# GpSimd's order in the token phase: the two power steps ahead of the scatters, and the first norm ahead of the softmax maximum

## The chip, the cores and the metric

The kernel runs on one core of a Trainium2 chip. The metric is the device time of one execution in microseconds. Five engines run side by side, each through its own instruction queue in order: TensorE (PE in the profile, its weight loads PEld), VectorE (DVE), ScalarE (ACT), GpSimd (POOL) and SyncE (SP, which here only starts DMAs). They meet only at semaphores that one engine counts up and another waits for.

## The reference

The program is a transformer block over 64 sequences of 64 tokens of width 256 (4096 tokens): cross-attention with 16 heads to a context of the same size, and a mixture of 32 experts, 4 of them for each token, with a shared expert. Cut to what matters:

```python
x = x + xattn(layernorm(x), ctx)          # q, k: rms_norm(... + bias) * gain; softmax over 64 keys
h = layernorm(x)
scores = softmax(h @ gate_w.T);  tw, ti = top_k(scores, 4)
rg, ru = h @ Rg.T, h @ Ru.T
y = sum over the 4 experts of  w_e * expert_e(rg, ru)
x = x + y + shared(h)
```

The first `layernorm` needs `rstd1 = (var + eps) ** -0.5`, the rms norms of q and k need `rqk = (mean square + eps) ** -0.5`, and the second `layernorm` needs `rstd2`. GpSimd takes these three powers.

## The kernel before

There are two blocks, one after the other. The first is the **token phase**: 32 tiles of 128 tokens go through a software pipeline of 38 steps, written out by hand for each engine. In step s the norm of tile s is taken, q and k of tile s-1 are made, the scores and softmax of tile s-2, attention output, residual and second norm of tile s-3, the gate of tile s-4, the rows' slots of tile s-5, and the rows of tile s-6 are scattered to the memory of their experts. Steps 8 to 31 are a loop of two steps a round; the first eight and the last six are written out. The second block, the experts and the combination, isn't touched; it starts when the first has ended.

What sets the order is each engine's own list in `body(s, ph)`:

- GpSimd (from line 733). It waits for `rows_done` and `sloti_done` of tile s-6 (VectorE writes `sloti` at the end of step s-1, L804). Then it adds `xrb = xres + bo` of tile s-3 (L748), starts four indirect DMAs (L752, the **scatters**, one for each of the four chosen experts), takes `rstd1` of tile s (L759, after `ln1_ve`, which VectorE gives with L823), `rqk` of tile s-1 (L764, after `msq_done`, which VectorE gives with L888) and `rstd2` of tile s-3 (L768, after `ln2_ve` of L932).
- VectorE (the list of calls from line 995). `norm1_stats`, `norm1_mean` (with q's bias inside) and `k_bias` come first, then `soft_max` (the maximum of the scores, L841), `mean_square` (L888), `o_norm`, `soft` (the subtraction of the maximum, L850), then `norm1` (L831, waits for `rstd1`), `k_norm` (L896, waits for `rqk`), `gate_top`, `residual` (L961, waits for `xrb`), `choose`, `gate_weights`, `norm2` (L970, waits for `rstd2`) and `slot_rows` (L796, L800, L804).
- TensorE takes in each step, among others, the turn of the normed x of the step before (`x_turn`, L458), the turn of q and k (`qk_turn`, needs `k_norm`), the scores (L514) and the attention output. ScalarE copies the results out of PSUM and takes the exponential.

Of the kernel before, what the change touches and what calls it, by code (L numbers as in the profile page):

```python
# [26 lines left out]
ALU = mybir.AluOpType  # L27
# [6 lines left out]
TILES = TOKENS // P  # L34
# [4 lines left out]
EXPERTS, TOPK = 32, 4  # L39
# [16 lines left out]
def live(i, n):  # L56

    return not isinstance(i, int) or 0 <= i < n


def past(i, k):

    return not isinstance(i, int) or i >= k


def landed(i, ring, slot, per=16):

    return (i - slot) * (per // ring) + per
# [24 lines left out]
def build(nc, a):  # L93
    ctx = ExitStack()
    with ctx:
        def sb(name, shape, dt=F32):
            return ctx.enter_context(nc.sbuf_tensor(name, shape, dt))
# [13 lines left out]
        xs_d = nc.dram_tensor("xs_d", [DUMP + SPARE * P, ROW], F32, kind="Internal").ap()  # L111
# [11 lines left out]
        mhalf = sb("mhalf", [P, 2])  # L123
# [47 lines left out]
        with ExitStack() as cx:  # L171
            def asb(name, shape, dt=F32):
                return cx.enter_context(nc.sbuf_tensor(name, shape, dt))

            def asem(name):
                return cx.enter_context(nc.semaphore(name))
# [13 lines left out]
            mean1 = asb("mean1", [P, 2, 2])  # L190
            rstd1 = asb("rstd1", [P, 2, 1])
# [5 lines left out]
            ssq = asb("ssq", [P, 2, 2])  # L197
            rqk = asb("rqk", [P, 2, 2])
# [17 lines left out]
            rgu = asb("rgu", [P, 2, TOPK, ROW])  # L216
# [15 lines left out]
            sloti = asb("sloti", [P, 2, TOPK], I32)  # L232
# [18 lines left out]
            ld_x, ld_ctx, ld_xres, v2_in, st_x1, st_x2t, sc_out = (  # L251
                [asem(f"{n}{k}") for k in range(2)]
                for n in ("ld_x", "ld_ctx", "ld_xres", "v2_in", "st_x1", "st_x2t", "sc_out"))
# [10 lines left out]
            preset = asem("preset")  # L264
            ln1_st, ln1_mv, ln1_ve, ln1_rstd, xn1_done = (asem(n) for n in ("ln1_st", "ln1_mv", "ln1_ve", "ln1_rstd", "xn1_done"))
            xnt_psum, xnt_done, q_psum, kv_psum = (asem(n) for n in ("xnt_psum", "xnt_done", "q_psum", "kv_psum"))
            qb_done, kb_done, v_done, ssq_done, msq_done, rqk_done, kn_done = (
                asem(n) for n in ("qb_done", "kb_done", "v_done", "ssq_done", "msq_done", "rqk_done", "kn_done"))
# [43 lines left out]
            def at_step(s, n):  # L312

                return isinstance(s, int) and s == n

            with nc.Block() as block:
# [415 lines left out]

                @block.gpsimd
                def _(pool):
                    def body(s, ph):
                        i, b = s - 6, ph % 2
                        if live(i, TILES):

                            pool.wait_ge(rows_done, i + 1)
                            pool.wait_ge(sloti_done, i + 1)  # L740
                        i, b = s - 3, (ph - 3) % 2
                        if live(i, TILES):
                            if past(i, 2):
                                pool.wait_ge(x1_done, i - 1)
                            if at_step(s, 3):
                                pool.wait_ge(bo_done, 1)
                            pool.wait_ge(ld_xres[b], landed(i, 2, b))
                            nc.gpsimd.tensor_tensor(xrb[:, b, :], xres[:, b, :], bo[:, :], ALU.add).then_inc(xrb_done, 1)  # L748
                        i, b = s - 6, ph % 2
                        if live(i, TILES):  # L750
                            for k in range(TOPK):
                                nc.gpsimd.indirect_dma_start(  # L752
                                    xs_d, bass.IndirectOffsetOnAxis(sloti[:, b, k:k + 1], 0), rgu[:, b, k, :], None)\
                                    .then_inc(sc_out[b], 16)
                        i, b = s, ph % 2
                        if live(i, TILES):
                            pool.wait_ge(preset, 3)
                            pool.wait_ge(ln1_ve, i + 1)
                            nc.gpsimd.tensor_tensor(rstd1[:, b, :], mean1[:, b, 1:2], mhalf[:, 0:1], ALU.pow)\  # L759
                                .then_inc(ln1_rstd, 1)  # L760
                        i, b = s - 1, (ph - 1) % 2
                        if live(i, TILES):
                            pool.wait_ge(msq_done, i + 1)
                            nc.gpsimd.tensor_tensor(rqk[:, b, :], ssq[:, b, :], mhalf[:, :], ALU.pow).then_inc(rqk_done, 1)  # L764
                        i, b = s - 3, (ph - 3) % 2
                        if live(i, TILES):
                            pool.wait_ge(ln2_ve, i + 1)
                            nc.gpsimd.tensor_tensor(rstd2[:, b, :], mean2[:, b, 1:2], mhalf[:, 0:1], ALU.pow)\  # L768
                                .then_inc(ln2_rstd, 1)
                    run(pool, body)  # L770
                    tails(pool, mybir.EngineType.Pool, 6 * GROUP, EXPERTS - 6 * GROUP, tail_out[2])
                    pool.wait_ge(tail_out[2], 16 * (EXPERTS - 6 * GROUP))
                    for k in range(2):
                        pool.wait_ge(sc_out[k], 16 * TOPK * TILES // 2)

                @block.vector
                def _(dve):
# [48 lines left out]
                    def norm1(s, ph):  # L826
                        i, b = s, ph % 2
                        if not live(i, TILES):
                            return
                        dve.wait_ge(ln1_rstd, i + 1)  # L830
                        nc.vector.tensor_scalar(xn1[:, b, :], xin[:, b, :], mean1[:, b, 0:1], rstd1[:, b, :],  # L831
                                                ALU.subtract, ALU.mult).then_inc(xn1_done, 1)

                    def soft_max(s, ph):
                        i, b = s - 2, ph % 2
                        if not live(i, TILES):
                            return
                        dve.wait_ge(s_psum, i + 1)
                        sv = s_ps.rearrange("p g (h k) -> p (g h) k", k=SEQ)
                        mv = smax[:, b, :, :].rearrange("p g h -> p (g h)")  # L840
                        nc.vector.tensor_reduce(mv, sv, AX.X, ALU.max).then_inc(smax_done, 1)  # L841
# [19 lines left out]
                    def k_bias(s, ph):  # L861
                        i, b = s - 1, (ph - 1) % 2
                        if not live(i, TILES):
                            return
                        if at_step(s, 1):
                            dve.wait_ge(ld_next, 16 * len(loads_next))
                        dve.wait_ge(kv_psum, i + 1)
                        nc.vector.tensor_tensor(kb[:, b, :], kv_ps[:, 0:DIM], bk[:, :], ALU.add).then_inc(kb_done, 1)
# [114 lines left out]
                    def body(s, ph):  # L983
                        if at_step(s, 1):
                            dve.wait_ge(ld_first, 16 * len(loads_first))
                        if at_step(s, 2):
                            set_up_biases()
                        if at_step(s, 3):
                            dve.wait_ge(ld_then, 16 * len(loads_then))
                            nc.vector.tensor_copy(tri_h[:, :], tri[:, :]).then_inc(halves_done, 1)  # L990
                            nc.vector.tensor_copy(ones_h[:, :], ones[:, :]).then_inc(halves_done, 1)
                            nc.vector.tensor_copy(free[:, :], ebase[:, :]).then_inc(free_done, 1)
                            dve.wait_ge(bias_psum, 1)
                            nc.vector.tensor_tensor(bo[:, :], bank4[:, 0:DIM], bo[:, :], ALU.add).then_inc(bo_done, 1)
                        norm1_stats(s, ph)
                        norm1_mean(s, ph)
                        k_bias(s, ph)
                        soft_max(s, ph)
                        mean_square(s, ph)
                        o_norm(s, ph)  # L1000
                        soft(s, ph)
                        norm1(s, ph)
                        k_norm(s, ph)
                        gate_top(s, ph)
                        if not live(s - 4, TILES):
                            rank_keep(s, ph)
                        residual(s, ph)
                        choose(s, ph)
                        gate_weights(s, ph)
                        norm2(s, ph)  # L1010
                        slot_rows(s, ph)
                    run(dve, body)


# [448 lines left out]
```

## Time and profile before

| | us |
|---|---|
| median of three runs | 907.26 (904.04 to 908.76) |
| the profiled execution | 908.54 |
| its span in the trace | 906.8 |
| busy in the span: PE, PEld, DVE, POOL, ACT | 783.1, 641.2, 587.5, 479.0, 474.3 |

The profiled execution lies 1.28 us over the median, and 1.74 us of it lie outside the span. Busy shares are averages over stages with different limits, so they don't tell what a change inside the token phase is worth. The token phase takes about the first 425 us; the first expert's rows are fetched at 438.6 us. The timeline of one engine gives start, duration, and behind it in brackets the idle time ahead of the instruction and what ended it.

### The profile page before, as it was taken

The page shows a single profiled execution, that of the slowest core. Times are in us where ns is not written, and L with a number is a line of the kernel's source. Part 1 is how long each engine was busy: PE and PEld are TensorE (multiplying, and loading weights), DVE is VectorE, ACT ScalarE, POOL GpSimd, SP SyncE. Part 2 cuts the span into 40 slices and gives each one's busy share as a digit, 9 for nine tenths or more (in the row PEclk, how much of TensorE's full clock was granted, in tenths as well). Part 3 has the DMA queues.
Part 4 walks back from the last instruction along what each step waited for, and adds up shares of the span by engine and source line. Part 5 has one row for each costly group of instructions (what it writes and reads, how often), then busy time and mean ns, then how long its engine had stood idle before and what let it go on. Part 6 is the DMA issues. An engine that isn't in the chain of part 4 may idle for free.

```text
span 906.8 us, 22261 instructions
## 1 busy us (share of the span) xinstructions
PE 783.1 (86%) x6034; PEld 641.2 (71%) x6035; DVE 587.5 (65%) x2017; ACT 474.3 (52%) x1411; POOL 479.0 (53%) x684
## 2 busy tenths in 40 slices
PE   4899888888889988872499999999999999899995
PEld 2566555665555655551498998989989989898984
DVE  2587777777777777643265665656656656477885
ACT  2688777777777777730244444444434444232331
POOL 1135555555555555545055555555555555666765
PEclk9999999999999999865699999999999999999998
DMA  6245445544544444748444443444444433487875
GB/s 202 82 136 160 155 152 161 159 159 155 161 161 151 149 146 144 232 161 233 129 130 122 132 129 122 128 130 124 129 128 122 130 120 115 152 259 229 265 245 166
DMA packets 101889, 142.01 MB, mean 157 GB/s; under 512 B 16171, under 2 KB 83043, under 8 KB 101219
## 3 DMA queue, kind: packets, MB, share of 16 engines
q1 hardware_dynamic: 87395, 101.18, 37.5%
q0 software_dynamic: 14080, 38.89, 12.1%
q10 hardware_dynamic: 384, 1.58, 0.7%
q8 instruction: 14, 0.23, 0.1%
q14 instruction: 16, 0.13, 0.0%
HBM read 86.73 MB, written 58.82 MB: 161 GB/s over the span
## 4 chain that ended last, share of the span: by engine, by line
PE 38%; DMA 4%; issue 4%; DVE 3%; POOL 2%; SPq 1%; POOLq 0%; DVEq 0%; ACT 0%
PE bank L1193 8%; PE bank L1201 8%; PE bank L1215 5%; PE bank L1217 5%; PE bank L1226 4%; PE bank L1208 4%; DMA got<-yt_d 3%; DVE acc L1390 2%; PE bank L1244 1%; PE bank L1255 1%; PE bank L1251 1%; POOL scaled L1326 1%; PE bank L1264 1%; DVE acc L1386 1%; DMA x2t<-xn2t_d 0%
## 5 line engine op out<-in xcount | busy, mean ns | idle before, releaser
L1315 POOL DMA_INDIRECT yt_d<-yo,name_i x160 | 157.7, 986 | 28.7 <-issue 22.5
L752 POOL DMA_INDIRECT xs_d<-rgu,sloti x128 | 125.3, 979 | 39.2 <-issue 36.1
L1193 PE MATMUL bank<-down_w,rdt 128*128 x320 | 97.6, 387 | 19.6 <-issue 18.5
L1360 DVE TENSOR_TENSOR h<-bank,gated 128x176 f32<-128x176 f32 x160 | 54.6, 341 | 86.7 <-ACT gated L1279 86.7
L1313 POOL TENSOR_TENSOR fence<-ones 128x1 f32<-128x1 f32 x160 | 29.5, 184 | 139.2 <-DVE name_i L1350 139.0
L1201 PEld LDWEIGHTS bank<-ht,rd_w 88*128 88x128 f32 x640 | 96.5, 191 | 8.4 <-issue 0.4
L1275 ACT ACTIVATE rdt<-bank 128x128 f32<-128x128 f32 x160 | 44.3, 277 | 104.4 <-PE bank L1201 104.3
L1201 PE MATMUL bank<-ht,rd_w 88*128 88x128 f32 x640 | 97.6, 274 | 0.0
L1279 ACT ACTIVATE gated<-bank 128x176 f32<-128x176 f32 x160 | 50.7, 317 | 87.2 <-PE bank L1217 87.2
L1349 DVE COPY yo<-bank 128x256 f32<-128x256 f32 x160 | 67.2, 420 | 25.8 <-PE bank L1193 25.7
L1355 DVE COPY ht<-bank 88x256 f32<-88x256 f32 x160 | 67.3, 421 | 21.6 <-PE bank L1208 12.4
L1226 PE MATMUL bank<-ident,xg 128*128 128x128 f32 x320 | 62.0, 276 | 19.1 <-DMA xg<-xs_d 18.5
L1283 ACT ACTIVATE xgt<-bank 128x256 f32<-128x256 f32 x160 | 61.3, 383 | 27.9 <-PE bank L1226 27.9
L1215 PE MATMUL bank<-up_w,xgt 128*128 x320 | 74.7, 315 | 0.0
L1217 PE MATMUL bank<-up_w,xgt 128*128 x320 | 74.5, 315 | 0.0
L1193 PEld LDWEIGHTS bank<-down_w,rdt 128*128 128x128 f32 x320 | 48.3, 191 | 24.6 <-issue 24.6
L1208 PE MATMUL bank<-ident,h 128*88 128x128 f32 x320 | 61.4, 272 | 1.1 <-DVE h L1360 1.1
L768 POOL TENSOR_TENSOR rstd<-mean,mhalf 128x1 f32<-128x1 f32 x32 | 17.5, 547 | 83.8 <-DVE mean L932 83.8
L481 PE MATMUL bank<-wkv,ctxt 128*128 128x512 f32 x128 | 61.1, 600 | 0.0
L1226 PEld LDWEIGHTS bank<-ident,xg 128*128 128x128 f32 x320 | 45.3, 143 | 21.3 <-DMA xg<-xs_d 19.8
L1217 PEld LDWEIGHTS bank<-up_w,xgt 128*128 128x128 f32 x320 | 54.8, 192 | 0.0
L841 DVE TENSOR_REDUCE smax<-bank 128x16 f32<-128x1024 f32 x32 | 39.2, 1224 | 20.4 <-PE bank L514 17.9
(163 smaller groups left out, 1925.9 us busy)
## 6 DMA issues: line engine op xcount, KB each, us to landing
xg<-xs_d SPq DMA_DIRECT2D x160, 128.5 KB, 2.1
got<-yt_d SPq DMA_DIRECT2D x32, 512.0 KB, 4.3
raw<-in_raw SPq DMA_DIRECT2D x32, 496.0 KB, 3.8
v<-v SPq DMA_DIRECT2D x128, 34.0 KB
xs_d<-in_spare SPq DMA_DIRECT2D x4, 1028.0 KB, 6.2
xin<-in_x SPq DMA_DIRECT2D x32, 128.0 KB, 3.6
ctxt<-in_ctxt SPq DMA_DIRECT2D x32, 128.0 KB, 3.9
xres<-in_x SPq DMA_DIRECT2D x32, 128.0 KB, 3.6
```

The lines of the kernel that those rows point to most:

```text
L481: m = nc.tensor.matmul(kv_ps, ctxt[:, b, c, :], wkv[:, c, :], start=(c == 0), stop=(c == CH - 1))
L752: nc.gpsimd.indirect_dma_start(xs_d, bass.IndirectOffsetOnAxis(sloti[:, b, k:k + 1], 0), rgu[:, b, k, :], None)\
L1193: nc.tensor.matmul(y_ps[b], rdt[:, b, :], weight(down_w, DOWN), start=True, stop=True)\
L1201: m = nc.tensor.matmul(rd_ps, rd_w[:, c, :], ht[:, b, c, :], start=(c == 0), stop=(c == 1))
L1208: m = nc.tensor.transpose(ht_ps[b][:, c * P:(c + 1) * P], h[:, b, c * HALF:(c + 1) * HALF], ident[:, :])
L1215: nc.tensor.matmul(gu_ps[b][:, 0:INNER], xgt[:, b, 0, :], w[:, 0:INNER], start=True, stop=True)
L1217: nc.tensor.matmul(gu_ps[b][:, INNER:2 * INNER], xgt[:, b, 1, :], w[:, INNER:2 * INNER], start=True, stop=True).then_inc(gu_psum, 1)
L1226: m = nc.tensor.transpose(xgt_ps[:, c * P:(c + 1) * P], xg[:, b, c * P:(c + 1) * P], ident[:, :])
L1283: nc.scalar.activation(xgt[:, b, :, :].rearrange("p c t -> p (c t)"), xgt_ps, ACT.Copy)\
L1315: nc.gpsimd.indirect_dma_start(yt_d, bass.IndirectOffsetOnAxis(name_i[:, b, :], 0), yo[:, b, :], None)\
L1349: nc.vector.tensor_copy(yo[:, o, :], y_ps[b]).then_inc(yo_done, 1)
L1355: nc.vector.tensor_copy(ht[:, b, :, :].rearrange("p c t -> p (c t)"), ht_ps[b])\
```

## The change

Only two lists are reordered. No instruction is added or taken away, and every wait goes with its instruction.

- GpSimd's step becomes: the waits for `rows_done` and `sloti_done`, `rstd1`, the first scatter, `rqk`, `xrb`, the other three scatters, `rstd2`.
- VectorE's step has `norm1` right behind `k_bias`, ahead of `soft_max`, where it stood behind `soft`.

```diff
+                    def scatter(s, ph, first, last):
+                        i, b = s - 6, ph % 2
+                        if not live(i, TILES):
+                            return
+                        for k in range(first, last):
+                            nc.gpsimd.indirect_dma_start(
+                                xs_d, bass.IndirectOffsetOnAxis(sloti[:, b, k:k + 1], 0), rgu[:, b, k, :], None)\
+                                .then_inc(sc_out[b], 16)
...
                             pool.wait_ge(rows_done, i + 1)
                             pool.wait_ge(sloti_done, i + 1)
+                        i, b = s, ph % 2
+                        if live(i, TILES):
+                            pool.wait_ge(preset, 3)
+                            pool.wait_ge(ln1_ve, i + 1)
+                            nc.gpsimd.tensor_tensor(rstd1[:, b, :], mean1[:, b, 1:2], mhalf[:, 0:1], ALU.pow)\
+                                .then_inc(ln1_rstd, 1)
+                        scatter(s, ph, 0, 1)
+                        i, b = s - 1, (ph - 1) % 2
+                        if live(i, TILES):
+                            pool.wait_ge(msq_done, i + 1)
+                            nc.gpsimd.tensor_tensor(rqk[:, b, :], ssq[:, b, :], mhalf[:, :], ALU.pow).then_inc(rqk_done, 1)
                         i, b = s - 3, (ph - 3) % 2
                         if live(i, TILES):
...
                             nc.gpsimd.tensor_tensor(xrb[:, b, :], xres[:, b, :], bo[:, :], ALU.add).then_inc(xrb_done, 1)
-                        (the four scatters, rstd1 and rqk stood here, in this order)
+                        scatter(s, ph, 1, TOPK)
                         i, b = s - 3, (ph - 3) % 2
                         if live(i, TILES):
                             pool.wait_ge(ln2_ve, i + 1)
...
                         k_bias(s, ph)
+                        norm1(s, ph)
                         soft_max(s, ph)
                         mean_square(s, ph)
                         o_norm(s, ph)
                         soft(s, ph)
-                        norm1(s, ph)
                         k_norm(s, ph)
```

## Rows read from the trace of the kernel before

**Rows 1.** Busy time of each engine in two stretches, with granted clock and DMA.
```profile
63.53:371.13 307.60, 273.77 (x2343) 182.85 (x2341) 230.40 (x833) 239.48 (x679) 167.55 (x208) 1.00 0.49 154
371.13:438.00 66.87, 33.26 (x220) 21.64 (x218) 28.55 (x119) 20.83 (x61) 31.91 (x39) 0.65 0.67 209
```
**Rows 2.** VectorE's waits, 105.02 to 343 us: us in total, times, longest.
```profile
DVE xn L831 <- POOL rstd L759: 32.7, 21, 1.6
DVE kb L896 <- POOL rqk L764: 5.4, 21, 0.3
```
**Rows 3.** Timeline of GpSimd, one step: start, us, operation, idle before.
```profile
205.38 0.73 POOL L748 TENSOR_TENSOR xrb<-xres,bo 128x256 f32<-128x256 f32 x1 [1.80 <-DVE sloti L804]
206.28 1.04 POOL L752 DMA_INDIRECT xs_d<-rgu,sloti  x1 [0.17 <-issue]
207.62 0.96 POOL L752 DMA_INDIRECT xs_d<-rgu,sloti  x1 [0.30 <-issue]
...
211.13 0.58 POOL L759 TENSOR_TENSOR rstd<-mean,mhalf 128x1 f32<-128x1 f32 x1
211.68 0.70 POOL L764 TENSOR_TENSOR rqk<-ssq,mhalf 128x2 f32<-128x2 f32 x1
...
217.25 0.73 POOL L748 TENSOR_TENSOR xrb<-xres,bo 128x256 f32<-128x256 f32 x1 [1.82 <-DVE sloti L804]
```
**Rows 4.** Timeline of VectorE, the same step.
```profile
204.91 0.17 DVE L804 CAST sloti<-slotf 128x4 int32<-128x4 f32 x1
205.34 0.43 DVE L811 BATCH_NORM_STATS2 stats<-xin 128x6 f32<-128x256 f32 x1 [0.26 <-issue]
...
206.35 0.15 DVE L823 TENSOR_SCALAR mean<-mean 128x1 f32<-128x1 f32 x1
...
207.10 1.22 DVE L841 TENSOR_REDUCE smax<-bank 128x16 f32<-128x1024 f32 x1 [0.27 <-PE bank L514]
...
208.95 1.22 DVE L850 TENSOR_TENSOR prob<-bank,smax 128x1024 f32<-128x1024 f32 x1
211.74 0.41 DVE L831 TENSOR_SCALAR xn<-xin,mean,rstd 128x256 f32<-128x256 f32 x1 [1.58 <-POOL rstd L759]
...
215.71 0.41 DVE L970 TENSOR_SCALAR xn<-x,mean,rstd 128x256 f32<-128x256 f32 x1
216.03 0.29 DVE L796 TENSOR_TENSOR picked<-chosen,rowof 128x128 f32<-128x128 f32 x1
...
216.78 0.17 DVE L804 CAST sloti<-slotf 128x4 int32<-128x4 f32 x1
216.85 0.42 DVE L811 BATCH_NORM_STATS2 stats<-xin 128x6 f32<-128x256 f32 x1
```
**Rows 5.** Timeline, 51 to 67 us, steps 4 to 6, scatters only from 64.45.
```profile
51.64 0.72 POOL L748 TENSOR_TENSOR xrb<-xres,bo 128x256 f32<-128x256 f32 x1
51.70 0.81 DVE L970 TENSOR_SCALAR xn<-x,mean,rstd 128x256 f32<-128x256 f32 x1 [0.31 <-POOL rstd L768]
...
55.82 1.22 DVE L841 TENSOR_REDUCE smax<-bank 128x16 f32<-128x1024 f32 x1 [0.97 <-PE bank L514]
...
56.97 0.16 DVE L888 TENSOR_SCALAR ssq<-ssq 128x2 f32<-128x2 f32 x1
...
61.34 0.15 DVE L932 TENSOR_SCALAR mean<-mean 128x1 f32<-128x1 f32 x1
...
61.57 0.55 POOL L768 TENSOR_TENSOR rstd<-mean,mhalf 128x1 f32<-128x1 f32 x1 [3.67 <-DVE mean L932]
...
66.13 1.23 DVE L841 TENSOR_REDUCE smax<-bank 128x16 f32<-128x1024 f32 x1 [0.97 <-PE bank L514]
```
**Rows 6.** Timeline of VectorE in step 32, which has no first norm.
```profile
377.65 0.35 DVE L896 TENSOR_SCALAR kb<-kb,rqk 128x256 f32<-128x256 f32 x1 [1.52 <-POOL rqk L764]
```
**Rows 7.** Timeline in step 36: a scatter, and VectorE's cast beside it.
```profile
408.25 0.96 POOL L752 DMA_INDIRECT xs_d<-rgu,sloti  x1 [0.30 <-issue]
...
408.64 0.17 DVE L921 CAST topif<-top8i 128x4 f32<-128x4 uint32 x1
```

More of the change, by code:

```diff
@@ L734, in _ @@
                 def _(pool):
+                    def scatter(s, ph, first, last):
[6 more added lines that the diff above has]
+                                .then_inc(sc_out[b], 16)
                     def body(s, ph):
-                        i, b = s - 6, ph % 2
+                        i = s - 6
                         if live(i, TILES):
@@ L748, in body @@
                             nc.gpsimd.tensor_tensor(xrb[:, b, :], xres[:, b, :], bo[:, :], ALU.add).then_inc(xrb_done, 1)
[L749 to L764, printed above, removed]
+                        scatter(s, ph, 1, TOPK)
                         i, b = s - 3, (ph - 3) % 2
```

## The prediction

> **What bounds the kernel now.** The change lies in the token phase, so I read that stage alone. The busy time by stretch comes first: from the 7th step's `xrb` to the 33rd's no engine fills its time (the fullest, TensorE, has 273.77 of 307.60 us, ScalarE 239.48, VectorE 230.40), and TensorE has its full clock [rows 1]. So a chain of waits sets the step, and the waits and the timelines have to name it. These 26 steps take 307.60 / 26 = 11.83 us each; the step shown takes 217.25 - 205.38 = 11.87 [rows 3].
>
> The table of waits names VectorE's longest: `norm1` waits for `rstd1`, 32.7 us in 21 steps, 1.56 each; `k_norm` waits for `rqk`, 0.26 each [rows 2]. The two timelines show why. GpSimd starts `xrb` when VectorE has written `sloti` (204.91 + 0.17), runs four scatters from 206.28, and takes `rstd1` only at 211.13 [rows 3], though its input had been ready since 206.35 + 0.15 = 206.50 [rows 4]. VectorE ends `soft` at 208.95 + 1.22 = 210.17 and starts `norm1` at 211.74, the moment `rstd1` ends; from there to `sloti` it runs almost without a gap to 216.95, and GpSimd's next `xrb` follows [rows 4, 3]. So the loop is closed: `sloti`, `xrb`, four scatters, `rstd1` (6.6 us on GpSimd), `norm1` to `sloti` (5.2 us on VectorE). Both engines are on it, one after the other.
>
> A second loop runs below it, through TensorE and ScalarE. In steps that have no scatter yet, `soft_max` starts at 55.82 and 66.13, each time after a wait of 0.97 for the scores: 10.31 us [rows 5]. That step already has all the work of TensorE and ScalarE, so 10.31 is the floor that the change can reach.
>
> **Part one: what is taken out of the loop.** `norm1` no longer stands between `soft` and `k_norm`, and `rstd1` and `rqk` no longer stand behind the scatters. So 1.56 + 0.26 us of waiting go from behind `soft` [rows 2]. What is late next has to be walked, since GpSimd now meets VectorE three times in a step. I count from S, the start of `soft_max`.
>
> **Part two: the new step on GpSimd.** `mean_square` starts 56.97 - 55.82 = 1.15 after S and lasts 0.16 [rows 5]; L888 is what `rqk` waits for. A hand-over from VectorE to a waiting GpSimd costs 61.57 - 61.49 = 0.08 (L932's end, and `rstd2`, which it released [rows 5]). So `rqk` starts at S+1.39 and ends at S+2.09 (0.70); I walk on from 2.08. The first scatter is over by then: it starts about 0.17 after `rstd1`, which ends just before `norm1` and so about 0.35 ahead of S; with its 1.04 us it ends near S+0.85. `xrb` follows at S+2.05 (operations on GpSimd overlap by 0.03: 211.13 + 0.58 against 211.68) and ends at S+2.78. Then three scatters: 0.17 to the first, 1.34 from the first to the second, 1.27 (0.96 + 0.30 and rounding) to the third, 0.96 for that: S+2.95, S+4.29, S+5.56, end S+6.52. `rstd2` starts 0.02 behind and lasts 0.58, like `rstd1` behind a scatter: S+7.12 [rows 3].
>
> That is the new wait. `rstd2`'s input is ready at 61.34 + 0.15 - 55.82 = S+5.67 [rows 5]. (The gate waits for ScalarE's copy of the logits and not for `k_norm`, so taking `norm1` out ahead of it doesn't bring it forward.) Unhindered, `norm2` could start 0.08 + 0.55 + 0.03 behind that, at S+6.33; now it starts at S+7.15. `gate_weights` ahead of it covers a little of the 0.8 us, so I look for a wait of about 0.7. Queued behind it on VectorE are `slot_rows`, and so `sloti`, the next statistics and the next `rstd1`.
>
> **Part three: back to the next S.** From `norm2` to `sloti` 216.78 - 215.71 = 1.07: S+8.22. From `sloti` to the next statistics 0.43 in one step and 0.07 in the other (the loop's branch falls on every second one); from these to the end of L823 206.50 - 205.34 = 1.16 [rows 4]. So `rstd1`'s input is ready at S+9.81 or S+9.45. Hand-over 0.08, 0.55 for the power when GpSimd has been idle [rows 5], 0.03 to `norm1` (211.74 against 211.71), and 0.32 to 0.34 from `norm1` to `soft_max` (as from `norm2` to `picked`, 216.03 - 215.71 [rows 4]): the next S is at S+10.81 or S+10.45, 10.63 on average. `k_bias` fits in while VectorE waits for `rstd1`. The scores are ready for S+10.31 by the lower loop, so they don't decide, by a narrow margin of 0.14 in every second step.
>
> What else moves, and what hides it. `xrb` comes 2.05 us behind S instead of 1.7 ahead of it: `residual` asks for it only behind the gate's first half: L932 starts at S+5.52 [rows 5], and ahead of it lie the addition and the statistics of `x1`, 0.42 each as those in rows 4, and three small operations of up to 0.17, so I estimate `residual` at S+4.2. That leaves 1.4 us of cover; if it were gone, each further microsecond would be on the path. Beside `xrb` VectorE now runs `soft` where it ran the statistics; these took 0.43 beside `xrb` and 0.42 without [rows 4], and `soft` too has one input in PSUM, so I count nothing. SP's load of the next `xres` waits for `xrb`, and so is issued about 1 us later; what stands behind it in SP's queue, the store of `x1`, waits for `residual` anyway, by the same estimate until S+4.6. The scatters' three last DMAs start some 0.3 to 2.5 us later against S than before; ScalarE asks for their end only in the next step. In steps 0 to 5 `norm1` moves into the 0.97 us that `soft_max` waits for the scores [rows 5]: nothing.
>
> **The sum.** 26 steps x (11.83 - 10.63) = 31.2 us. In step 32 `k_norm` waits 1.52 us for `rqk` behind the scatters [rows 6]; of that I count 1 us, an estimate: TensorE, which needs `k_norm`, has other work for part of it. From step 33 on there is neither `rstd1` nor `rqk`, and TensorE, busy for 33.26 of 66.87 us in that stretch, has a granted clock of 0.65 on average there, between its levels of 1.2 and 2.4 GHz [rows 1]: counted as it is, with 4 us either way for how far the clock follows. Total 32. The profiled execution took 908.54, so 876.3; against the median, 1.28 lower, 875. I take **876**.
>
> **A place where a rule is weighed.** In a step without scatters `norm2` ran from 51.70 beside `xrb` (51.64 to 52.36) and took 0.81 us, against 0.41 otherwise [rows 5, 4]: so on this chip a `tensor_scalar` of VectorE from SBUF to SBUF is held up by a GpSimd operation, for 0.40 here. With the change `k_norm`, of that kind and 0.35 long [rows 6], starts at about S+3.05, beside the second scatter, and the gate's small operations beside the others, where before `soft_max` and `soft` ran, which read PSUM. The nearest row says that a scatter and a small cast don't hold each other up: 0.96 and 0.17 us [rows 7]. No row has a large one beside a scatter; the price of that lies between 0 (by rows 7) and 0.35 a step (the scatter waits for all of `k_norm`). I take 0, as rows 7 hold a scatter and rows 5 don't. A gain from it is excluded, since a held-up instruction is only later. The other order, in which `k_norm` waits for the scatter, makes `rstd2`'s input up to 0.82 later, S+6.49, and stays hidden behind the third scatter's end.
>
> The Trainium skill speaks against the change here: "SBUF — State Buffer", section "Who interferes with whom", says that a VectorE instruction in a two-port mode, which `tensor_scalar` can enter, and a GpSimd instruction block each other fully, whichever comes second, and "SBUF: two separate sides" adds that descriptors of DMAs issued by GpSimd can't be written meanwhile. By that rule the time would be the first rival's.
>
> **The rivals.**
> 1. *The second scatter waits for `k_norm`.* Rows 5 speak for it, rows 7 against. 0.35 x 26 = 9.1 us: **885**. Chance 0.17.
> 2. *GpSimd is quicker than the walk, and the lower loop takes over.* If the hand-overs lose 0.3 us, TensorE and ScalarE set 10.31: 26 x 1.52 + 1 = 40.5 us less: **868**. For it: the margin of 0.14. Chance 0.08.
> 3. *Half of it is eaten.* GpSimd stands still at `rqk`, with `xrb`, three scatters and `rstd2` queued behind it; if ScalarE's squares, and so `mean_square`, come 0.6 us later than in rows 5, all of them do, and 15.6 us of the gain go: **892**. Chance 0.06. At 1.2 us nothing is left: **907**, chance 0.04.
> 4. *Slower: the three scatters are drawn out by the gate's SBUF-to-SBUF instructions.* They now run in the stretch S+2.95 to S+6.52, which is VectorE's gate. Each would have to take 0.40 us more for the gain of 1.20 a step to be gone, which is the price of rows 5 once for each; at twice that it is 3 x 0.80 - 1.20 = 1.2 us a step, 31 us more: **940**. Rows 7 speak against it. Chance 0.07.
>
> **How the numbers follow.** The forecast, 872 to 881 with the clock's part, has 0.58. A measurement of this kernel can tell about 0.5% (4.5 us) from no change. Faster holds the forecast and the rivals 1, 2 and the first half of 3: 0.89. Within it 0.04, slower 0.07. The range from 866 to 889 takes in the forecast and the rivals 1 and 2.
>
> **What would show it.** In the profile after, `norm1` stands ahead of `soft_max` and hardly waits beyond `k_bias`; `k_norm` follows `soft` without a wait; `norm2` has a new wait for `rstd2` (L768's successor) of about 0.7 us, and GpSimd no longer waits for `ln2_ve` ahead of it but stands idle ahead of `rstd1`. `soft_max` comes every 10.6 us. A second scatter of 1.3 us and more would mean rival 1; a `soft_max` that waits about 1 us for the scores in every step, rival 2; an `rqk` later than 1.5 us behind S, rival 3; scatters of 1.4 us and more, rival 4. The prediction is wrong if the step isn't near 10.6 us, or if the expert phase, which is not touched, moves.

## The result and the profile after

The changed kernel takes 877.34 us (median of four, 876.16 to 879.25) against 906.74 before (median of four): a ratio of 0.968, 95% interval 0.965 to 0.971. The forecast was 876. The profiled execution has a span of 876.3 us, 30.5 less than before. In the brackets of the rows, `issue` stands for idle time that ended without anything that the profile shows.

The waits of the changed kernel, 105.02 to 330 us, in the columns of [rows 2]; two on VectorE, two on GpSimd:

```profile
DVE xn L974 <- POOL rstd L772: 9.8, 21, 0.5
DVE xn L835 <- POOL rstd L753: 6.9, 21, 0.3
...
POOL rstd L753 <- DVE mean L827: 54.7, 21, 2.8
...
POOL rqk L759 <- DVE ssq L892: 12.4, 21, 0.6
```

The 1.56 us that `norm1` waited for `rstd1` [rows 2] are 0.33 now, `k_norm`'s wait for `rqk` is gone, and `norm2` (here L974) has the new wait that was looked for, 0.47 us in each of 21 steps, where about 0.7 was expected. GpSimd now stands idle ahead of `rstd1` and `rqk`, not ahead of `rstd2`.

One step of the changed kernel, GpSimd and then VectorE, to be laid beside [rows 3, 4]:

```profile
204.24 0.55 POOL L753 TENSOR_TENSOR rstd<-mean,mhalf 128x1 f32<-128x1 f32 x1 [2.42 <-DVE mean L827]
204.97 1.04 POOL L740 DMA_INDIRECT xs_d<-rgu,sloti  x1 [0.18 <-issue]
206.59 0.73 POOL L759 TENSOR_TENSOR rqk<-ssq,mhalf 128x2 f32<-128x2 f32 x1 [0.59 <-DVE ssq L892]
207.30 0.72 POOL L767 TENSOR_TENSOR xrb<-xres,bo 128x256 f32<-128x256 f32 x1
208.20 1.04 POOL L740 DMA_INDIRECT xs_d<-rgu,sloti  x1 [0.18 <-issue]
...
210.81 0.96 POOL L740 DMA_INDIRECT xs_d<-rgu,sloti  x1 [0.30 <-issue]
211.78 0.59 POOL L772 TENSOR_TENSOR rstd<-mean,mhalf 128x1 f32<-128x1 f32 x1
```

```profile
202.93 0.17 DVE L808 CAST sloti<-slotf 128x4 int32<-128x4 f32 x1
203.01 0.42 DVE L815 BATCH_NORM_STATS2 stats<-xin 128x6 f32<-128x256 f32 x1
...
204.83 0.47 DVE L835 TENSOR_SCALAR xn<-xin,mean,rstd 128x256 f32<-128x256 f32 x1 [0.33 <-POOL rstd L753]
205.22 1.21 DVE L845 TENSOR_REDUCE smax<-bank 128x16 f32<-128x1024 f32 x1
...
208.17 0.36 DVE L900 TENSOR_SCALAR kb<-kb,rqk 128x256 f32<-128x256 f32 x1
...
210.72 0.15 DVE L936 TENSOR_SCALAR mean<-mean 128x1 f32<-128x1 f32 x1
...
212.40 0.41 DVE L974 TENSOR_SCALAR xn<-x,mean,rstd 128x256 f32<-128x256 f32 x1 [0.47 <-POOL rstd L772]
```

With S = 205.22, `rqk` starts at S+1.37 (1.39 was walked), `xrb` at S+2.08 (2.05), the second scatter at S+2.98 (2.95); the last scatter ends at S+6.55 (6.52), `rstd2` ends at S+7.15 (7.12), and `norm2` starts at S+7.18 (7.15). `rstd2`'s input is there at S+5.65.

The starts of `soft_max` in the last two steps of the pipeline that have one, before and after (each from the timeline of VectorE):

```profile
373.08 1.22 DVE L841 TENSOR_REDUCE smax<-bank 128x16 f32<-128x1024 f32 x1 [0.97 <-PE bank L514]
384.57 1.23 DVE L841 TENSOR_REDUCE smax<-bank 128x16 f32<-128x1024 f32 x1 [2.50 <-issue]
```
```profile
344.31 1.23 DVE L845 TENSOR_REDUCE smax<-bank 128x16 f32<-128x1024 f32 x1 [0.97 <-PE bank L514]
353.66 1.23 DVE L845 TENSOR_REDUCE smax<-bank 128x16 f32<-128x1024 f32 x1 [0.91 <-PE bank L514]
```

From the first step with scatters (66.13 before [rows 5], 65.5 after) to step 32 there are 26 steps: 306.95 us before, 278.8 after, 11.81 and 10.72 us each. That is 28.2 us. Step 32 gives 384.57 - 373.08 = 11.49 against 9.35, 2.1 more. With the 0.6 that it led by at the start of these steps, the changed kernel is 30.9 ahead by the last of these four rows; at the first fetch of the experts (438.6 before, 408.5 after) 30.1, and the expert phase, untouched, keeps that: 30.5 at the end.

### The profile page after: what moved, and what is told of

Read it like the earlier page. It is cut to its first block, busy times and chain, and to the rows that moved or that the text cites. A ratio compares the mean times of both kernels' runs of the same rounds, so it can differ in the third digit from the quotient of the medians.

```text
span 876.3 us, 22261 instructions
## 1 busy us (share of the span) xinstructions
PE 777.2 (89%) x6034; PEld 639.1 (73%) x6035; DVE 593.4 (68%) x2017; ACT 469.4 (54%) x1411; POOL 482.0 (55%) x684
## 4 chain that ended last, share of the span: by engine, by line
PE 39%; DMA 4%; issue 4%; DVE 3%; POOL 2%; SPq 1%; POOLq 0%; DVEq 0%; ACT 0%
PE bank L1197 9%; PE bank L1205 8%; PE bank L1219 6%; PE bank L1221 6%; PE bank L1230 4%; PE bank L1212 4%; DMA got<-yt_d 2%; DVE acc L1394 2%; DMA x2t<-xn2t_d 1%; PE bank L1268 1%; PE bank L1248 1%; POOL scaled L1330 1%; PE bank L1259 1%; PE bank L1255 1%; DVE wts L1399 1%
## 5 line engine op out<-in xcount | busy, mean ns | idle before, releaser
L740 POOL DMA_INDIRECT xs_d<-rgu,sloti x128 | 127.5, 996 | 41.7 <-issue 31.6
L1330 POOL TENSOR_TENSOR scaled<-got,wts 128x512 f32<-128x512 f32 x32 | 34.5, 1077 | 32.6 <-DMA got<-yt_d 28.9
```

The costliest lines, as they stand in the source:

```text
L740: nc.gpsimd.indirect_dma_start(xs_d, bass.IndirectOffsetOnAxis(sloti[:, b, k:k + 1], 0), rgu[:, b, k, :], None)\
```

## The experiments

Steps are the mean from the first to the last start of `soft_max` between 60 and 318 us, of the one profiled execution of each kernel. Times are medians of two to eight runs; for the kernel before they are the medians of three sets of runs. Each ratio is to the kernel before in the same set.

| kernel | step, us | time, us | ratio to before (95%) |
|---|---|---|---|
| before | 11.80 | 903.0 to 907.3 | 1 |
| changed | 10.74 | 877.34 | 0.968 (0.965 to 0.971) |
| changed, again | 10.74 | 876.70 | 0.971 (0.967 to 0.975) |
| GpSimd's order alone | 10.34 | 866.39 | 0.955 (0.952 to 0.958) |
| VectorE's order alone | 16.4 | 1022.75 | 1.129 (1.127 to 1.131) |
| changed, `rstd2` ahead of the last scatter | 10.35 | 868.25 | 0.960 (0.957 to 0.962) |
| changed, all scatters behind `xrb` | 11.87 | 906.14 | 1.001 (0.999 to 1.003) |
| GpSimd's order alone, `rstd2` ahead of the last scatter | 10.30 | 867.79 | 0.960 (0.957 to 0.963) |
| changed, one matmul twice | 10.74 | 876.07 | 0.970 (0.968 to 0.972) |
| GpSimd's order alone, `rstd2` ahead of the last scatter, one matmul twice | 10.58 | 870.62 | 0.964 (0.961 to 0.967) |

**GpSimd's order alone.** The edit to the changed kernel:

```diff
                         k_bias(s, ph)
-                        norm1(s, ph)
                         soft_max(s, ph)
...
                         soft(s, ph)
+                        norm1(s, ph)
                         k_norm(s, ph)
```

> GpSimd's new order as in the changed kernel, but VectorE's old order (the first norm back behind the subtraction of the maximum). Theory (the loop runs through GpSimd and VectorE; the gain is rstd1 and rqk leaving the scatters, and the move of norm1 only puts a wait for rstd1 ahead of the softmax maximum): the maximum no longer waits for rstd1, so from sloti (8.3 us behind the maximum) over statistics and k_bias the next maximum could start at 10.0 to 10.2 us, and TensorE's scores hold it at 10.31 to 10.35: a step of 10.33 in place of 10.72, 26 x 0.39 = 10 us less than the changed kernel, 867 us. Rival (both halves of the change are needed, since norm1 behind the subtraction holds k_norm and TensorE up by its 0.4 us in every step): 26 x 0.3 to 0.4 more, 885 to 888 us.

866.39 us, the theory's number. Beside GpSimd's new order the move of `norm1` brought nothing; it cost 11 us. Rows of one step show the maximum held by the scores, and `norm1` and `k_norm` without a wait; the last is one of VectorE's waits, 105.02 to 300 us:

```profile
201.36 1.23 DVE L845 TENSOR_REDUCE smax<-bank 128x16 f32<-128x1024 f32 x1 [0.25 <-PE bank L514]
...
204.33 0.41 DVE L835 TENSOR_SCALAR xn<-xin,mean,rstd 128x256 f32<-128x256 f32 x1
...
204.65 0.35 DVE L900 TENSOR_SCALAR kb<-kb,rqk 128x256 f32<-128x256 f32 x1
```
```profile
DVE smax L845 <- PE bank L514: 2.1, 9, 0.2
```

`norm2` still waits 0.47 for `rstd2` there. But the maximum waits for the scores in every second step only (9 times in 19 steps); in the others it starts right behind `k_bias`, so `norm2`'s wait still reaches it. With `rstd1` and `norm1` out of the way to the maximum, VectorE's loop has come down just about to the floor, not far below it.

**VectorE's order alone.** The move of `norm1` in the kernel before, with GpSimd's list as it was.

> VectorE's new order alone: norm1 ahead of the softmax maximum, GpSimd's old order. Theory: the maximum now waits for rstd1 behind xrb and the four scatters, so the chain becomes sloti to rstd1 6.6 us, 0.4 to the maximum, and 7.7 from there to sloti: 14.7 us a step, 26 x 2.9 = 75 us over the kernel before, 975 to 985 us. Rival (the order of VectorE hardly matters, as norm1's place only moves a wait): about 907 us.

1022.75 us: the theory's way, some 40 us further. The waits between 105.02 and 300 us:

```profile
DVE xn L831 <- POOL rstd L759: 55.9, 12, 5.2
DVE rowof L788 <- ACT rgl L720: 12.5, 12, 1.2
DVE x L961 <- PE bank L556: 8.9, 12, 0.8
...
PE bank L547 <- DVE on L878: 42.2, 11, 4.4
```

`norm1`, and behind it on VectorE the maximum and the attention output, waits 4.7 us in each step. The expectation's walk gave 14.7 a step; the other 1.7 are two waits that it didn't have, 1.0 for ScalarE's copy of the logits and 0.7 for the projection. TensorE stands still for 3.8 us a step ahead of L547 (the turn of the attention output), and behind that its matmuls are slow. The stretch 60 to 300 us, in the columns of [rows 1], and three groups of matmuls of one step (timeline of TensorE), with the first and the last of them in the changed kernel below:

```profile
60.00:300.00 240.00, 183.67 (x1332) 129.54 (x1330) 130.59 (x467) 134.00 (x386) 96.46 (x119) 0.83 0.37 114
```
```profile
300.88 0.69 PE L547 MATMUL bank<-ident,on 128*128 128x128 f32 x2 [3.99 <-DVE on L878]
301.36 0.79 PE L575 MATMUL bank<-raw 128*128 128x176 f32 x2
...
302.64 2.05 PE L556 MATMUL bank<-wo,ot 128*128 128x256 f32 x4
```
```profile
207.17 0.44 PE L547 MATMUL bank<-ident,on 128*128 128x128 f32 x2
...
208.10 1.11 PE L556 MATMUL bank<-wo,ot 128*128 128x256 f32 x4
```

The granted clock is 0.83 in the loop, where it was 1.00 [rows 1]; L556 takes 2.05 us against 1.11 in the changed kernel, and from the start of L547 to the end of L556 it is 3.81 us against 2.04.

**`rstd2` ahead of the last scatter**, in the changed kernel:

```diff
-                        scatter(s, ph, 1, TOPK)
+                        scatter(s, ph, 1, TOPK - 1)
                         (rstd2, as it was)
+                        scatter(s, ph, TOPK - 1, TOPK)
```

> The changed kernel with one more move on GpSimd: rstd2 ahead of the fourth scatter in place of behind it. Theory (the 0.47 us that norm2 waits for rstd2 behind the scatters are now what sets the step): norm2 no longer waits, the step goes from 10.72 to 10.25 and is caught by TensorE's floor of 10.31: 26 x 0.4 = 10.5 us less, 867 us. Rival (that wait only takes the place of one that follows, such as the wait of the softmax maximum for rstd1): no change, 877 us.

868.25 us, a step of 10.35, and no wait of `norm2` among VectorE's; GpSimd now waits for `rstd2`'s input (105.02 to 300 us):

```profile
POOL rstd L772 <- DVE mean L937: 9.6, 19, 0.6
```

So the new wait behind the scatters was what set the changed kernel's step.

**All scatters behind `xrb`.** The first scatter joins the other three (`scatter(s, ph, 0, TOPK)` there).

> The changed kernel with all four scatters behind xrb: rstd1, rqk, xrb, four scatters, rstd2. Theory (the scatters ahead of rstd2 are on the loop, one after the other; the first one is free where it stands because GpSimd waits for the mean square there anyway): rstd2 comes one scatter, 1.27 us, later in each step, a step of 11.95, 26 x 1.25 = 32 us more than the changed kernel, 909 us: all of the gain is gone although rstd1 and rqk still stand ahead of the scatters. Rival (what counts is that rstd1 and rqk left the scatters): 877 us.

906.14 us: all of the gain is gone with one scatter's place. The waits between 105.02 and 300 us have `rstd2` 1.7 us late in each of 16 steps, 1.25 more than in the changed kernel:

```profile
DVE xn L973 <- POOL rstd L771: 27.6, 16, 1.8
...
POOL rqk L758 <- DVE ssq L891: 27.8, 16, 1.7
```

The 1.7 us that GpSimd waits for the mean square are where the first scatter had been free.

**What the floor is.** Three more kernels, and the changed kernel again beside them on the same chip.

> The changed kernel as it is, on the same chip as the three that follow, as their measure: 877 us, a step of 10.72 us, 0.47 us of waiting for rstd2 ahead of norm2 in each step.

> GpSimd's new order with rstd2 ahead of the fourth scatter, and norm1 back behind the subtraction: both ways of shortening the loop through GpSimd and VectorE at once. Theory (each alone already brings the step to TensorE's floor of 10.30 us, so the second has nothing left to take): 866 to 868 us, a step of 10.30. Rival (10.30 is only the sum of what each gained, and the two add up): a step of 9.9, 856 us.

> The changed kernel with one matmul of the token phase done twice (the first expert-weight product of the step, 128x176, 0.30 us more on TensorE in each step, the same result). Theory (GpSimd and VectorE set the step at 10.72, TensorE's own work 10.30): the extra 0.30 us fit in, 0 to 2 us more, 877 to 879 us. Rival (TensorE already sets it): 32 x 0.30 = 10 us more, 887 us.

> The kernel with both shortenings of the loop, and the same matmul done twice. Theory (there TensorE sets the step): each of the some 28 steps is 0.30 us longer, 8 to 10 us more than without it, 875 us. Rival (something else holds the step at 10.30): no more than without it, 867 us.

The doubled matmul is one line of the first expert-weight product:

```diff
                         nc.tensor.matmul(up_ps[:, 0:INNER], raw[:, b, o_ug:o_ug + RANK],
                                          raw[:, b, o_cg:o_cg + INNER], start=True, stop=True)
+                        nc.tensor.matmul(up_ps[:, 0:INNER], raw[:, b, o_ug:o_ug + RANK],
+                                         raw[:, b, o_cg:o_cg + INNER], start=True, stop=True)
```

Both shortenings at once give what each gives, 867.79 us: the rival, by which they add up, falls. The maximum now waits for the scores in every step, 0.76 us on average (105.02 to 300 us):

```profile
DVE smax L846 <- PE bank L514: 14.5, 19, 1.0
```

In the changed kernel the doubled matmul costs nothing (876.07 against 876.70, the step 10.74 in both). In the kernel with both shortenings it makes the step 10.58 instead of 10.30, nearly all of its 0.30 us. So TensorE's work sets the step there and doesn't in the changed kernel.

The time of the last kernel rose by 2.8 us only, where 8 to 10 were expected. The step's part came: the last `soft_max` starts at 352.8 us in place of 343.1, 9.7 later. What follows gave 4.6 back before the first fetch of the experts (404.0 against 398.9). The first 20 us behind the last `soft_max`, in the columns of [rows 1], without and with the doubled matmul:

```profile
343.10:363.10 20.00, 12.54 (x98) 9.09 (x96) 10.15 (x41) 6.64 (x16) 8.59 (x11) 0.74 0.62 214
```
```profile
352.80:372.80 20.00, 11.72 (x106) 8.14 (x104) 11.67 (x46) 9.01 (x24) 11.74 (x14) 0.92 0.71 227
```

TensorE keeps more of its clock there with the doubled matmul (0.92 against 0.74), and gets through more in the same time. That this is what gave the 4.6 us back isn't shown: the kernel with all scatters behind `xrb` has 0.76 in that stretch and comes from its last `soft_max` to the first fetch in 51.7 us, nearly as soon as the 51.2 here. The rest of the missing 5 to 7 us isn't settled either: in these two profiled executions the expert phase, which is the same code, differs by 4.1 us as well.

## Why the prediction was right

**The loop.** Named rightly: with `rstd1` and `rqk` ahead of the scatters the step fell from 11.81 to 10.72, and the place of single scatters on GpSimd moves the time by 9 us one way and 29 us the other. From `rqk` to `norm2` the walk of the step holds to 0.03 us in every row shown.

**The step's size.** 10.63 was walked, 10.72 measured, so 28.2 us instead of 31.2. The largest part is the piece from `norm1` to `soft_max`: 0.39 and not 0.33, as `norm1` itself takes 0.47 where it took 0.41 [rows 4]; the first scatter starts while it runs. The rest are 0.03 to 0.07 between S and `norm2`. The wait of `norm2` was put at about 0.7 and is 0.47, as `gate_weights` ahead of it ends later than thought; that is no term of the sum.

**The end of the pipeline.** Step 32 gave 2.1 where 1 was counted. The stretch behind the last `soft_max`, counted as it is, took 54.8 us to the first fetch of the experts where it had taken 54.0. The 3.0 us too many in the loop and the 1.1 too few in step 32 are of opposite sign, and that the forecast of 876 came so near owes something to luck.

**The floor.** 10.31, read in steps without scatters [rows 5], is what three kernels run at (10.30 to 10.35). Rival 2's time, 868, is theirs.

**What the prediction missed** is half of the change. It walked the two parts together and took `norm1`'s new place as part of the gain, as `norm1` "no longer stands between `soft` and `k_norm`". But in its old place it costs next to nothing: `gate_top` behind it has to wait for ScalarE's copy anyway, which the prediction itself said, and `rstd2`'s input comes at S+5.68 with GpSimd's order alone, at S+5.65 in the changed kernel. Ahead of the maximum, `norm1`'s wait for `rstd1` (0.33 a step) and its 0.4 us stand on the loop. Walking VectorE's old order with GpSimd's new list would have led to the floor of 10.31, and so to the 868 of rival 2; 866.39 was measured.

**The rivals.** Rival 1, the second scatter held up by `k_norm`: the rows have `k_norm` at 208.17 for 0.36 us beside the scatter of 208.20, which takes 1.04, as the first scatter behind a computation did before [rows 3]. No hold-up. The rule of the Trainium skill ("SBUF — State Buffer", section "Who interferes with whom") that the two block each other fully doesn't show in this pair; it does fit `norm2` beside `xrb` [rows 5]. A small hold-up does show beside the first scatter, which starts while `norm1` runs: `norm1` takes 0.47 in the changed kernel, and with `rstd2` ahead of the last scatter it takes 0.41 and the scatter 1.16. Rival 3: `rqk` came at S+1.37, not late. Rival 4: scatters of 0.96 and 1.04, not 1.4. The way to lose the gain that wasn't among the rivals is the fourth experiment's: one more scatter ahead of `rstd2`.

**Readings that were off and carry nothing.** The last three scatters start 2.4 to 2.5 us later against S by the prediction's own walk and [rows 3, 4], not 0.3 to 2.5. If `k_norm` had waited for the second scatter, `rstd2`'s input would by that walk have come up to 0.94 later (2.95 + 1.04 - 3.05) and not 0.82, and not been hidden whole; that order didn't occur. And the statistics beside `xrb` read `xin`, which lies in SBUF, so they were no measure for `soft`, which reads PSUM; `soft` took 1.21 us beside `xrb`, against 1.22 before [rows 4].

## What to carry to other kernels

An engine with a fixed list that several others wait for is best read as a row of due times: put each result ahead of long work only if somebody waits for it before that work would end, and put long pieces where the engine would wait anyway. A new order on one engine should be walked once without the matching move on the other; here the second half of a pair took back about a quarter of what the first half gave. And when a loop's wait is taken out, measure the distance to the next loop (0.4 us a step here), since that is all that a further move can bring.

## What the runs showed of the hardware

- **With a pause in every step TensorE didn't keep its clock.** With idle stretches of 3.8 us in each step of 16.4 (VectorE's order alone) the granted clock was 0.83 from 60 to 300 us, a mean over its two levels of 1.2 and 2.4 GHz; in the loops of the other kernels it was 1.00. Matmuls behind the pause took 0.79 us instead of 0.46 (L575). Of the two waits behind them, 1.0 and 0.7 us, the changed kernel, with the same order on VectorE and the full clock, has 0.25 of the first and none of the second. So beyond its own length the pause cost an estimated 1.5 us a step.
- **The end of the pipeline goes with the clock in part only.** From the last `soft_max` to the first fetch of the experts it takes 51.2 to 56.0 us in the ten profiled executions. The same changed kernel took 54.8 us with 0.76 granted in the first 20 us and 52.6 with 0.93. The three executions with 0.84 to 0.93 need 51.2 to 52.6; of the seven with 0.66 to 0.76 five need 54.0 to 56.0, but the two whose steps were longest or were not shortened (VectorE's order alone, and all scatters behind `xrb`), both at 0.76, need 51.7. So a low clock alone doesn't make it long. What else does, and why the clock holds longer in some, isn't shown.
